# VectorE's small operations and grid passes interleaved in a fused recurrent-attention and FP4 feed-forward kernel

**Profiler page.** The page is one execution under the profiler, slowest core; times in us unless marked ns, Lnnn a source line. Parts: engine busy times, 40 slices in busy tenths (PEclk is TensorE's granted clock), DMA queues, the critical chain, the costliest instruction groups (busy, mean ns, idle before and its releaser), DMA issues.

```text
span 1970.8 us, 33673 instructions; the slowest of 8 cores (1960.8 to 1970.8 us)
## 1 busy us (share of the span) xinstructions
PE 1692.0 (86%) x9837; PEld 852.2 (43%) x10016; DVE 1532.3 (78%) x2712; ACT 791.3 (40%) x1202; POOL 643.5 (33%) x522
## 2 busy tenths in 40 slices
PE   1688888888893699899998999889999899998998
PEld 1333343433441344444444444444444444444444
DVE  7588898888972788787887778887787877887874
ACT  3355555555551233333333333333333333333332
POOL 6345455555542122232222222223222232222322
PEclk9899899999997799999999999999999999999999
DMA  9644444344327011121111211111111112111211
GB/s 206 154 117 144 135 140 133 122 150 149 101 80 199 28 47 49 44 71 53 44 49 44 68 56 44 49 44 60 60 49 48 45 59 64 45 49 44 69 45 38
DMA packets 147764, 157.51 MB, mean 80 GB/s; under 512 B 95617, under 2 KB 116097, under 8 KB 147330
## 3 DMA queue, kind: packets, MB, share of 16 engines
q1 hardware_dynamic: 140162, 146.95, 24.6%
q0 software_dynamic: 7424, 8.40, 2.9%
HBM read 124.40 MB, written 39.32 MB: 83 GB/s over the span
## 4 chain that ended last, share of the span: by engine, by line
DVE 27%; PE 24%; issue 11%; POOL 2%; SPq 2%; DMA 2%; ACT 1%; DVEq 1%; ACTq 0%; POOLq 0%
PE psG L1029 6%; PE psH L1035 6%; DVE bsc L858 6%; PE psD L1074 5%; PE psD L1119 4%; DVE hs L873 4%; DVE hs L852 3%; DVE bsc L861 3%; DVE brs L864 3%; DVE xf L873 2%; DVE hs L875 2%; SPq L769 2%; POOL xq L804 2%; DVE hs L866 1%; DVE xf L875 1%
## 5 line engine op out<-in xcount | busy, mean ns | idle before, releaser
L804 POOL TENSOR_TENSOR hq<-hs,bsc 128x512 bf16<-128x512 f32 x192 | 189.1, 985 | 782.0 <-DVE hs L875 767.1
L1029 PE MATMUL psG<-wgT,xqT 128*128 128x512 bf16 (+1 forms) x1472 | 333.3, 365 | 7.0 <-ACT hs L962 2.2
L1035 PE MATMUL psH<-wuT,xqT 128*128 128x512 bf16 (+1 forms) x1505 | 335.6, 362 | 1.6
L1074 PE MATMUL psD<-wdT,hqT 128*128 128x512 bf16 x1375 | 324.0, 380 | 1.8
L954 ACT ACTIVATE zz<-hs 128x512 bf16<-128x512 f32 x192 | 114.0, 594 | 386.8 <-DVE hs L866 386.7
L1035 PEld LDWEIGHTS psH<-wuT,xqT 128*128 128x128 bf16 x1536 | 151.0, 98 | 155.4 <-issue 1.9
L1029 PEld LDWEIGHTS psG<-wgT,xqT 128*128 128x128 bf16 x1536 | 150.2, 100 | 156.4 <-issue 14.2
L852 DVE TENSOR_TENSOR hs<-hs,psH 128x512 f32<-128x512 f32 x192 | 123.2, 642 | 109.5 <-PE psH L1035 78.8
L309 POOL TENSOR_TENSOR ws<-ws,brs 128x1024 f32<-128x1024 f32 (+1 forms) x68 | 131.2, 1930 | 180.4 <-DVE ws L403 173.0
L1074 PEld LDWEIGHTS psD<-wdT,hqT 128*128 128x128 bf16 x1408 | 131.4, 98 | 129.5 <-issue 1.3
L1119 PE MATMUL psD<-wP,xam 128*128 128x512 bf16 x512 | 154.6, 457 | 25.8 <-ACT xam L982 25.8
(11 more groups left out here) (92 smaller groups left out, 2569.3 us busy)
## 6 DMA issues: line engine op xcount, KB each, us to landing
x_sb<-x SPq DMA_DIRECT2D x32, 512.0 KB, 4.0
xf<-x SPq DMA_DIRECT2D x32, 512.0 KB, 4.4
xres<-x SPq DMA_DIRECT2D x32, 512.0 KB, 3.5
out<-xres SPq DMA_DIRECT2D x64, 256.0 KB, 2.0
ws<-wg SPq DMA_DIRECT2D x22, 512.0 KB, 3.7
ws<-wu SPq DMA_DIRECT2D x22, 512.0 KB, 3.8
ws<-wd SPq DMA_DIRECT2D x16, 512.0 KB, 4.5
xnT_d<-xnT SPq DMA_DIRECT2D x8, 1024.0 KB, 6.7
```

Source lines behind the costliest of these rows:

```text
L804: e.tensor_tensor(dst.rearrange("p (b k) -> p b k", k=16), source(n).rearrange("p (b k) -> p b k", k=16), bsc2[:, n % 4, 0:nb].unsqueeze(2 ...
L1029: mm = e.matmul(psG[m % 2][:, 0:w], xqT[:, j % 2, kc, :], wgT[:, kc, s0:s0 + w], start=(kc == 0), stop=(kc == KC - 1))
L1035: mm = e.matmul(psH[m % 2][:, 0:w], xqT[:, j % 2, kc, :], wuT[:, kc, s0:s0 + w], start=(kc == 0), stop=(kc == KC - 1))
L1074: mm = e.matmul(psD[:, 512 * h:512 * h + 512], hqT[:, m % 4, c, :], wdT[:, gk, 512 * h:512 * h + 512], start=(gk == 0), stop=(gk == DC - 1))
```

**Starting point.**

| | before |
|---|---|
| time, median of 3 runs | 1973.92 us (1970.63 to 2070.95) |
| time of the profiled execution | 1972.53 us, span 1970.8 us |
| busy over the span | TensorE (PE) 1692.0, VectorE (DVE) 1532.3, ScalarE (ACT) 791.3, GpSimd (POOL) 643.5 us |
| 0 to 170 us, start | PE 100.75, DVE 122.82 us |
| 170 to 580 us, phase 1 | PE 351.69, DVE 353.04, ACT 235.80, POOL 219.11 us |
| 580 to 650 us, from phase 1 to phase 2 | PE 39.72, DVE 19.54 us |
| 1300 to 1600 us, phase 2 | PE 278.35, DVE 238.90, ACT 107.52, POOL 75.04 us |

**Reference program.**

```python
# x: (16, 2048, 1024); DIM 1024, 16 heads of 64; feed-forward width 2816
xn = layernorm(x)
# attention branch
q, k, v = heads(xn @ Wq.T), heads(xn @ Wk.T), heads(xn @ Wv.T)
q, k = elu(q) + 1, elu(k) + 1
kv_state = einsum('bhnd,bhne->bhde', k, v);  k_state = k.sum(axis=2)
attn = einsum('bhnd,bhde->bhne', q, kv_state) / max(einsum('bhnd,bhd->bhn', q, k_state), 1e-6)
local = three-tap convolution of xn along the sequence + conv_b
s = (attn + local) @ Wp.T + bp
# feed-forward branch; quant: blocks of 16, scale = max(max|x| / 6, 1e-12),
# x / scale rounded to the grid 0, 0.5, 1, 1.5, 2, 3, 4, 6, times scale
gate = quant(xn) @ quant(w_gate).T
y    = quant(xn) @ quant(w_up).T
h    = silu(gate) * y
g = silu(quant(h) @ quant(w_down).T)
out = x + s * g
```

**Patch.** In phase 2, a job's four operations (maxima, scaling, reciprocal, product) and the two grid passes of the job before no longer stand as two blocks: the first grid pass stands behind the maxima, the second behind the scaling, and in three jobs of each tile the attention's first small operation stands behind the reciprocal. Every operation signals a semaphore of its own and is waited for only where it is read. ScalarE's absolute values of x stand one segment later, behind that segment's SiLU, and the absolute value of a hidden segment ahead of the copy of turned x. TensorE turns the next tile's x behind both halves of the projection instead of between them.

In phase 1, grid passes and evictions alternate on VectorE, the moments of an x tile are interleaved with the small operations of a weight task, VectorE's first part and GpSimd's product each run one task further ahead, and the turning of x and of weights each come one unit later in the slot. ScalarE's copies out of psT come later too.

```diff
                             output(n - 1)
                 product(LEAD)
                 output(LEAD - 1)
+                product(LEAD + 1)
                 for s in range(NSLOT):
                     g, sp = divmod(s, 12)
                     w = task_of(s)
                     if w is not None:
-
-                        e.wait_ge(wback, w + 1)
-                        if w + 1 < NW:
-                            product(w + 1)
                         output(w)
+                        if w + 2 < NW:
+                            product(w + 2)
                     if tile_of(s) is not None:
...
-                def moments(i):
+                def part(i):
                     e.wait_ge(x_in[i % 2], 16 * (i // 2 + 1))
                     if i >= 2:
                         e.wait_ge(xst, i - 1)
                     for h in range(2):
-                        s_.up(e.bn_stats(bn[:, i % 2, h, :], x_sb[:, i % 2, 512 * h:512 * h + 512]))
-                    e.wait_ge(s_.sem, s_.n)
-                    s_.up(e.bn_aggr(mv[:, i % 2, :], bn[:, i % 2].rearrange("p a b -> p (a b)")))
-                    e.wait_ge(s_.sem, s_.n)
+                        e.bn_stats(bn[:, i % 2, h, :], x_sb[:, i % 2, 512 * h:512 * h + 512]
+                                   ).then_inc(parts, 1)
...
+                def front(w, i=None):
+
+                    if i is not None:
+                        part(i)
+                    if w is not None:
+                        sw = tasks[w][3]
+                        nb = sw // 16
+                        e.wait_ge(w_in[w % 4], 16 * (w // 4 + 1))
+                        e.tensor_reduce(bsc[:, w % 4, 0:nb],
+                                        ws[:, w % 4, 0:sw].rearrange("p (b k) -> p b k", k=16),
+                                        AX.X, ALU.max, apply_absolute_value=True).then_inc(wmost, 1)
+                    if i is not None:
+                        gather(i)
+                    if w is not None:
+                        e.wait_ge(wmost, w + 1)
+                        e.tensor_scalar(bsc[:, w % 4, 0:nb], bsc[:, w % 4, 0:nb], 1.0 / 6.0, 1e-12,
+                                        ALU.mult, ALU.max).then_inc(wscaled, 1)
+                    if i is not None:
+                        variance(i)
+                    if w is not None:
+                        e.wait_ge(wscaled, w + 1)
+                        if w >= 2:
+                            e.wait_ge(wy, w - 1)
+                        e.reciprocal(brs[:, w % 2, 0:nb], bsc[:, w % 4, 0:nb]).then_inc(wfront, 1)
+
...
                 for s in range(NSLOT):
-                    g, sp = divmod(s, 12)
-                    w = task_of(s)
+                    w, i = task_of(s), tile_of(s)
                     if w is not None:
-                        back(w)
+                        grid_up(w)
                     if tile_of(s - 1) is not None:
                         shift(tile_of(s - 1))
                     if s:
-                        leave(s - 1)
-                    if w is not None and w + 2 < NW:
-                        front(w + 2)
-                    if tile_of(s) is not None:
-                        moments(tile_of(s))
-                leave(NSLOT - 1)
+                        leave(s - 1, 0)
+                    if w is not None:
+                        grid_down(w)
+                    if s:
+                        leave(s - 1, 1)
+                    front(w + 3 if w is not None and w + 3 < NW else None, i)
+                leave(NSLOT - 1, 0)
+                leave(NSLOT - 1, 1)
...
-                    if tile_of(s - 2) is not None:
-                        evac_x(tile_of(s - 2))
-                    if task_of(s - 1) is not None:
-                        evac_w(task_of(s - 1))
                     w = task_of(s)
                     if tile_of(s - 1) is not None:
                         norm(tile_of(s - 1))
+                    if tile_of(s - 2) is not None:
+                        evac_x(tile_of(s - 2))
                     if w is not None and w + 1 < NW:
                         absolute(w + 1)
+                    if task_of(s - 1) is not None:
+                        evac_w(task_of(s - 1))
...
                 for s in range(NSLOT):
                     g, sp = divmod(s, 12)
-                    if tile_of(s - 2) is not None:
-                        turn(("x", tile_of(s - 2)))
                     for u, kind, a, b in units_of(s):
                         if sp == 0 and b == 0:
                             e.wait_ge(x_ev, GT * (g + 1))
...
                             mm = e.matmul(psU[u % 4][:], ones[0:1, :], ones[0:1, :].unsqueeze(1).broadcast_to([1, 4, P]),
                                           start=False, stop=True)
                         mm.then_inc(unit, 1)
-                        if u % 2 == 0 and task_of(s - 1) is not None:
+                        if u % 2 == 0 and tile_of(s - 2) is not None:
+                            turn(("x", tile_of(s - 2)))
+                        if u % 2 and task_of(s - 1) is not None:
                             turn(("w", task_of(s - 1)))
                     if sp % 2 == 0 and 2 <= sp <= 8:
...
-            def front(n):
+            def step(n, b=None, rest=None):
...
                     e.wait_ge(xnrm, j + 1)
                 if n >= 4:
                     e.wait_ge(quant, n - 3)
-                s_.up(e.tensor_reduce(bsc2[:, n % 4, 0:nb], blk3, AX.X, ALU.max,
-                                      apply_absolute_value=True))
-                e.wait_ge(s_.sem, s_.n)
-                s_.up(e.tensor_scalar(bsc2[:, n % 4, 0:nb], bsc2[:, n % 4, 0:nb], 1.0 / 6.0, 1e-12,
-                                      ALU.mult, ALU.max))
-                e.wait_ge(s_.sem, s_.n)
-                s_.up(e.reciprocal(brs2[:, n % 2, 0:nb], bsc2[:, n % 4, 0:nb]))
-                e.wait_ge(s_.sem, s_.n)
+                e.tensor_reduce(bsc2[:, n % 4, 0:nb], blk3, AX.X, ALU.max,
+                                apply_absolute_value=True).then_inc(most, 1)
+                if b is not None:
+                    grid_up(b)
+                e.wait_ge(most, n + 1)
+                e.tensor_scalar(bsc2[:, n % 4, 0:nb], bsc2[:, n % 4, 0:nb], 1.0 / 6.0, 1e-12,
+                                ALU.mult, ALU.max).then_inc(scaled, 1)
+                if b is not None:
+                    grid_down(b)
+                e.wait_ge(scaled, n + 1)
+                e.reciprocal(brs2[:, n % 2, 0:nb], bsc2[:, n % 4, 0:nb]).then_inc(recip, 1)
+                if rest is not None:
+                    attend_max(*rest)
+                e.wait_ge(recip, n + 1)
                 e.tensor_tensor(blk3, blk3, brs2[:, n % 2, 0:nb].unsqueeze(2).broadcast_to([P, nb, 16]),
                                 ALU.mult).then_inc(prod, 1)
-
...
-            front(0)
-            front(1)
-            back(0)
-            back(1)
+            step(0)
+            step(1, 0)
+            grid_up(1)
+            grid_down(1)
             for j in range(NT):
                 for k in range(NSEG):
                     n = job["h", j, k]
-                    front(n)
-                    if k == 1 and j:
-                        attend(j - 1, 2)
-                    if k or j:
-                        back(n - 1)
+                    rest = {5: (j, 0), 0: (j - 1, 1), 1: (j - 1, 2)}.get(k)
+                    step(n, n - 1 if j or k else None, rest if j or k == 5 else None)
                     if k in (1, 2) and j + 1 < NT:
-                        front(n + 1)
-                        back(n)
-                    if k == 0 and j:
-                        attend(j - 1, 1)
+                        step(n + 1, n)
                     if k == 2 and j == 0:
                         bias_row()
                     if k == 4 and j:
                         update(j - 1)
-                    if k == 5:
-                        attend(j, 0)
-            back(NJ - 1)
-            attend(NT - 1, 1)
-            attend(NT - 1, 2)
+            grid_up(NJ - 1)
+            grid_down(NJ - 1)
+            for r in (1, 2):
+                attend_max(NT - 1, r)
+                attend_divide(NT - 1, r)
             update(NT - 1)
 
         def scalar2(e):
...
                     gate(j, k)
+                    if k in (2, 3) and j + 1 < NT:
+                        absolute(job["x", j + 1, k - 2])
 
                     m = NSEG * j + k - 3
                     if m >= 0:
...
                     if k == 3 and j:
                         gate_down(j - 1)
                         evac_a(j - 1, 1)
+                    absolute(job["h", j, k])
                     if k == 4 and j + 1 < NT:
                         evac_x(j + 1)
-                    absolute(job["h", j, k])
                     if k == 0 and j + 1 < NT:
                         norm(j + 1)
-                    if k in (1, 2) and j + 1 < NT:
-                        absolute(job["x", j + 1, k - 1])
...
                     project(j - 1, 0)
```

(106 more changed lines are left out.)

**Effect.** The edit cost 4.0% of the run time.

| | before | after |
|---|---|---|
| time, median | 1972.56 us | 2051.91 us |
| ratio of the times | 1 | 1.0401 (95% interval 1.0378 to 1.0425) |
| span of the profiled execution | 1970.8 us | 2050.5 us |
| busy over the span: TensorE, VectorE | 1692.0, 1532.3 us | 1711.3, 1613.6 us |

The change made the kernel 4% slower, where 1902 us had been forecast. One of the four runs of each kernel, 2070.95 and 2098.40 us, had one die at a lower clock and is left out of the ratio.

The account below looks back on a forecast made before the run. The prediction took TensorE to bound phase 2, with TensorE and VectorE both near the bound in phase 1. Its sum was 1974 - 60 - 20 = 1894 us; taking off less, it said 1902 us, range 1860 to 1945.

Parts of the forecast that it names:

- VectorE's chain gets 3 to 4 us a tile shorter: Phase 2: three gaps of 0.11 us less in each of eight jobs, with forgone overlap 3 to 4 us a tile.
- TensorE's wait when turning x goes, 60 us: Phase 2: nearly all of TensorE's 2.0 us wait a tile for GpSimd's scaled x goes, 60 us over 31 tiles.
- Phase 1 gives 20 us: Phase 1: later turning and work further ahead take about half of 52 us of turning waits, 20 us.
- The way to the other side, 1990 us: Phase 2: VectorE stalls 1 us in each of eight jobs, late copy of turned x delays TensorE; slower by over 2%: 0.04.

**Why the prediction was wrong.**

**The main cause.** The interleaving puts GpSimd's multiplication by the scale beside VectorE's product with the reciprocals, and the two do not run together. The product, both of whose operands lie in SBUF, took 1332 ns in the mean for hidden segments instead of 651, and 1437 ns for x instead of 693; all but four of the 256 were stretched. In the job looked at it ended 0.54 us after GpSimd did. When GpSimd's multiplication alone was held back until the product was done, with VectorE's order unchanged, the product fell to 647 ns and the kernel from 2051.91 to 1878.87 us, 4.7% faster than before the change. Part of these 173 us is TensorE's clock, which followed: from 700 to 1900 us it fell to half in 3 places instead of 23, and its mean rose from 0.96 to 0.99. The Trainium skill, page "SBUF — State Buffer", section "Who interferes with whom", has this as a rule: a VectorE instruction with two SBUF inputs contends with a GpSimd instruction that reads SBUF, one with at most one SBUF input outside the two-port modes does not. The trace agrees on both halves: 1.44 us beside GpSimd for the product, 0.69 us beside GpSimd for the multiplication with an operand in PSUM.

**The step that failed: VectorE's chain gets 3 to 4 us a tile shorter.** The prediction counted three gaps of 0.11 us less in each of eight jobs, which is 2.6 us and not 3 to 4, and took the lengths of the operations as given. The gaps mostly went, but the product's length did not stay: 8 x 0.7 = 5.6 us a tile came on top. Over the run, 192 products of hidden segments took 255.7 us and 64 of x took 64 x 1437 ns = 92.0 us; without the meeting they take 192 x 647 ns = 124.2 and 64 x 692 ns = 44.3 us. That is 179 us of VectorE's time, beside the 173 us that the kernel fell by. A warning stood in the trace before: the scaling of x, on 32 elements, was read as taking 0.60 us, while the same operation on a hidden segment took 0.18 us. It was the one that ran beside GpSimd (from 1399.74 to 1400.80 us; the scaling ended at 1400.84). In the new order it takes 0.16 to 0.18 us in all of phase 2. The meeting was not removed but moved from a small operation to a large one.

**TensorE's wait when turning x goes, 60 us.** The prediction put the second half of the projection into the time in which TensorE waits for GpSimd's scaled x. That wait went, from 58.3 us to none from 700 to 1900 us, but 98.2 us came up one step later, where the turning of the next hidden segment waits for ScalarE's copy of turned x. ScalarE makes that copy behind an absolute value that needs the stretched product. With VectorE's old program put back and all else kept, the kernel took 1922.41 us, 2.5% faster than before, so this part of the change does help. But it helps in another way than the prediction had it: the two waits around the turning together are still 48 us there. The larger part of its 51 us is TensorE's clock, which the sum left out. Before, the granted clock fell to 0.50 (1.2 GHz) behind the wait, and the second half of the projection took 3.48 us, where the first took 1.89; over the run the projection took 154.6 us, and 120.8 us without that wait in its middle, 34 us less. After the change the projection takes 125.4 us, but the gate products behind the new wait became slower in their turn (388 ns in the mean instead of 365), so that the mean granted clock from 1300 to 1600 us stayed at 0.97.

**Phase 1 gives 20 us.** The prediction took a little under half of 52 us of waits for turning. The first copy of turned x in phase 2 came 5.6 us earlier on the slowest cores, and 13.9 us earlier on that of another run with the same phase 1 (605.2 against 619.1 us). In the mean of the eight cores it is 8 us (609.0 against 617.4), and 13 us in the three other runs with this phase 1. That is less than forecast; part of TensorE's waits for turning gave way to waits for VectorE's eviction of K and Q, 17.6 and 14.0 us.

**The way to the other side, 1990 us.** The prediction named a delayed VectorE and ScalarE's late copy of turned x as what could make the kernel slower, and gave it 4 chances in 100. The late copy is there. The prediction put the stall down to grid passes that wait for the absolute value; that wait is only 7.7 us from 700 to 1900 us. What did stall is the next job, which waits 85.7 us for a SiLU that stands in ScalarE's order behind the absolute value of the product just made; before, two grid passes lay between and covered the trip. With SiLU moved ahead of the absolute value the kernel took 2003.21 us, 49 us less than after the change. This is the second cause. As the two act on each other, their prices are not to be added up: with GpSimd held back the wait for SiLU was even longer, 107.3 us, and the loss was gone. No run had both, GpSimd held back and SiLU moved ahead.

**What to carry to other kernels.**

Before moving operations on VectorE, look up what GpSimd does at the new time: here a product with two SBUF operands, and even a scaling with one, was held until GpSimd's multiplication had ended, and GpSimd is released by the very operation that one moves. An order that closes 0.1 us gaps can pay for it with 0.7 us. Where they meet, move GpSimd: here one wait on the slack engine turned 4% slower into 4.7% faster. A small operation that takes three times its usual length in some places is a sign to look for the other engine in that stretch.

**What the runs showed of the hardware.**

- VectorE's product does not run beside GpSimd's multiplication but is held for the whole of it, in either order of the kernel: a 128x512 float32 product of 0.69 us that starts 0.16 us behind a GpSimd multiplication of 1.06 us takes 1.44 us, and one that starts 0.36 us behind takes 1.25 us. Both end 0.54 to 0.55 us after GpSimd. GpSimd's own 1.06 us did not change.
- It can be GpSimd that is held, too: with four of its multiplications moved into the old order's products, two of its updates of x took 3.13 us in a row (from 1430.68 us) instead of 2.49, beside two grid passes that took 1.76 and 1.57 us instead of 0.68 and 0.69.
- A scaling of 32 float32 elements a partition, 0.18 us, was held to 0.60 us until 0.04 us after GpSimd, although it reads only one tensor. The maxima, which read one tensor as well, kept 0.68 us beside GpSimd (in the run with GpSimd held back, 1413.37 us, while GpSimd ran from 1413.04 to 1414.10).
- A wait of TensorE of 2.04 us was followed by about 3.4 us at half the clock (windows of 2 us at 0.85, 0.50 and 0.80), which took 1.6 us more for one half projection (3.48 against 1.89 us). It was so in 23 of the 29 tiles from 700 to 1900 us.
- A wait added to an engine with slack is not free. Holding back four of eight of GpSimd's multiplications in the old order until the grid passes of a later job cost 6.3%; TensorE's turnings then waited 117.1 us for GpSimd, and the normalisation of x 134.3 us for its load.
